# A new order of the delta turn on all engines, and a two-deep pipeline of batches in the first stage

### Which function is being tuned?

```python
# x: (8, 512, 256); 8 heads of 128; nh = 2
q = l2norm(silu(conv(x @ Wq))) / sqrt(128)
k = l2norm(silu(conv(x @ Wk)))                 # two keys per token
v = silu(conv(x @ Wv))                         # two values per token
beta = 2 * sigmoid(x @ Wb)
g = -exp(A_log) * softplus(x @ Wa + dt_bias)
def step(state, inp):
    q_t, k_t, v_t, b_t, g_t = inp
    state = state * exp(g_t)[..., None, None]
    for j in range(2):
        kj = k_t[:, j]
        corr = einsum('bhk,bhkv->bhv', kj, state)
        u = (v_t[:, j] - corr) * b_t[:, j][..., None]
        state = state + einsum('bhk,bhv->bhkv', kj, u)
    return state, einsum('bhk,bhkv->bhv', q_t, state)
o = scan(step)
o = o * rsqrt(mean(o * o) + 1e-5) * norm_w * silu(x @ Wg)
out = o @ Wo
```

### Which lines change?

In the first stage TensorE turns batch b + 1 before it makes the gate columns of batch b, in a second pair of banks (the unused half of `ps_tab`); VectorE takes the moments of batch b + 2, then the remainder of b, then the normalised rows of b + 2; the load of b + 2 waits for the normalised rows of b in place of their turned copy. `gate_rows`, `root`, `rows_out` and `gates_out` hold the lines of the old loop.

In the delta stage K0, K1 and half of V0 of the next unit are projected in the turn before, the gate is projected early into a bank of `lev`, the turned output goes to `ob`, and the first `chain_u` of the next turn stands at the end of a turn. The masks of the inverse move from VectorE to ScalarE, the last one as one copy with the turned block; the sum of squares of the output moves into ScalarE's accumulation. Tables are loaded two units ahead. On VectorE the convolutions and `end_keys` are spread otherwise over the chain.

```diff
+        ps_x = [ps("t_ps_x", [P, 2, L]), ps_tab[:, 0:2, :]]
...
             def turn(b, par, more):
-                sp.wait_ge(s["t_xT"], b + 1)
+                sp.wait_ge(s["t_xn"], b + 1)
                 if more:
                     load_x(b + 2, par)
                 sp.wait_ge(s["t_xlo"], b + 2)
...
+            def turn_rows(b, par):
+                pe.wait_ge(s["t_xn"], b + 1)
+                for k in range(KD):
+                    for m in range(TT):
+                        mm = nc.tensor.transpose(ps_x[par][:, k, m * P:(m + 1) * P], xn[:, m, k * P:(k + 1) * P], cc["ident"])
+                mm.then_inc(s["t_tr"], 1)
...
+            turn_rows(0, 0)
+            with pe.Fori(0, B // 2 - 1) as pair:
...
+                    turn_rows(b + 1, 1 - par)
+                    gate_rows(b, par)
+            turn_rows(B - 1, 1)
+            gate_rows(B - 2, 0)
+            gate_rows(B - 1, 1)
...
+                    root(b + 2)
+                    rows_out(b + 1, 1 - par, pair + par)
+                    gates_out(b)
...
+            def moments(b, par, pair):
+                dve.wait_ge(s[f"t_x{par}"], 16 * pair + 16)
+                for m in range(TT - 1):
+                    V.bn_stats(stats[:, m, :], x[par][:, m, :])
+                ch.link(V.bn_stats(stats[:, TT - 1, :], x[par][:, TT - 1, :]))
+                V.memset(a_rec[:, 0, 0:1], 0.0)
+                for m in range(TT - 1):
+                    V.bn_aggr(mv[:, m, :], stats[:, m, :])
+                V.bn_aggr(mv[:, TT - 1, :], stats[:, TT - 1, :]).then_inc(s["t_mv"], 1)
+
+            def normed(b, par):
+                dve.wait_ge(s["t_std"], b + 1)
+                dve.wait_ge(s["t_tr"], b + 1)
+                ch.link(V.reciprocal(rstd[:], rstd[:]))
+                for m in range(TT):
+                    ins = V.tensor_scalar(xn[:, m, :], x[par][:, m, :], mv[:, m, 0:1], rstd[:, m:m + 1], ALU.subtract, ALU.mult)
+                ins.then_inc(s["t_xn"], 1)
+
+            def rest(b, par):
+                dve.wait_ge(s["t_xhi"], b + 1)
+                V.tensor_tensor(x_lo[par][:], ps_x[par][:], x_hi[par][:], ALU.subtract).then_inc(s["t_xlo"], 1)
...
+                    moments(b + 2, par, pair + 1)
+                    rest(b, par)
+                    normed(b + 2, par)
...
+        gate_b = lev[:, 1].rearrange("p c n -> p (c n)")
+        BANK = {K0: r[0][:], K1: r[1][:], V0: r[2][:], QB: r[3][:], V1: r[2][:], GB: gate_b}
+        TURN = {K0: 0, K1: 1, V0: 2, QB: 3, V1: 4}
+        PROJ = {K0: 0, K1: 1, V0: 2, GB: 3, QB: 4, V1: 5}
...
-                sp.wait_ge(s["d_bv"], 2 * u + 2)
-                tables(u + 1, 1 - par)
...
+                sp.wait_ge(s["d_bv"], 2 * u + 4)
+                tables(u + 2, par)
...
+                        mm = M.matmul(lev[0:C, e, p, 0:C], last[h, 0, p, :], last[h, 1, p, :], start=True, stop=True)
...
             def chain_u(u, par, c):
                 if c == 0:
-                    pe.wait_ge(s["d_oT"], u + 1)
...
-                    pe.wait_ge(s["d_qg"], made)
                     pe.wait_ge(s["d_at"], made)
-                    pe.wait_ge(s["d_on"], u + 1)
                 pe.wait_ge(s["d_us"], NC * u + c + 1)
                 if c < NC - 1:
                     M.matmul(chn[:, 2, :], kend[(q + 2) % QN][:, c, :], us[:], start=True, stop=True).then_inc(s["d_ds"], 1)
                 dst = ob[:, c // 2, :]
+                if c == 0:
+                    pe.wait_ge(s["d_qg"], u + 1)
+                    pe.wait_ge(s["d_oT"], u + 1)
                 mm = M.matmul(dst, at[(q + 2) % QN][:, c, :], us[:], start=(c % 2 == 0), stop=False)
                 if ready is not None:
-                    have_mask(u, ready)
+                    ready()
...
-                if own:
-                    pe.wait_ge(s["d_qsq"], u + 1)
-                    project(u, par, K1)
-                chain_u(u, par, 0)
-                if own:
-                    pe.wait_ge(s["d_bv"], 2 * u + 1)
-                    project(u, par, V0, (0,))
+                if own or inverse:
+                    project(u, par, V0, (1,))
                 chain_s(u, q, 0, made)
                 if own:
-                    project(u, par, V0, (1,))
+                    project(u, par, GB, (0,))
                 chain_ks(u, q, 1)
+                if own:
+                    project(u, par, GB, (1,))
+                chain_u(u, par, 1)
...
+                chain_s(u, q, 4, made, (lambda: have_inverse(u, own)) if inverse else None)
                 if inverse:
                     nu_small(u, o)
+                chain_ks(u, q, 5)
+                if own:
+                    pe.wait_ge(s["d_kend"], 2 * u + 4)
+                    pe.wait_ge(s["d_ksq"], 2 * u + 2)
+                    transposes(qtr_b, lambda m: qT[:, m * P:(m + 1) * P], TT, s["d_qtr"])
+                if inverse:
+                    have_mask(u, 0)
                 chain_u(u, par, 5)
-                if own:
-                    pe.wait_ge(s["d_gate"], u + 3)
-                    spread_end(u + 1)
-                chain_s(u, q, 5, made, 0 if inverse else None)
                 if inverse:
                     un_small(u)
+                chain_s(u, q, 5, made)
+                if own:
+                    pe.wait_ge(s["d_conv"], 5 * u + 6)
+                    spread_end(u + 1)
+                    spread_read(u + 1)
                 chain_ks(u, q, 6)
                 if own:
-                    pe.wait_ge(s["d_conv"], 5 * u + 6)
-                    spread_read(u + 1)
+                    if hp * QN + q == H - 1:
+                        pe.wait_ge(s["d_x"], 32 * b + 64)
+                    pe.wait_ge(s["d_wlo"], u + 2)
+                    pe.wait_ge(s["d_at"], u + 2)
+                    project(u + 1, 1 - par, K0, (0,))
                 if inverse:
                     have_U(u, 0)
                     have_copy(u, 0)
...
                     nu_mid(u, o)
                 chain_s(u, q, 6, made)
                 if own:
+                    project(u + 1, 1 - par, K0, (1,))
                     spread_start(u + 1)
                 if inverse:
                     have_mask(u, 1)
...
                 chain_u(u, par, 7)
                 if own:
                     pe.wait_ge(s["d_silu"], 5 * u + 7)
+                    pe.wait_ge(s["d_exp"], 3 * u + 5)
+                    transposes(vtr_b[0], lambda c: keys(vT)[:, c, :], HC, s["d_vtr"])
                     pe.wait_ge(s["d_exp"], 3 * u + 6)
-                    transposes(vtr_b[0], lambda c: keys(vT)[:, c, :], HC, s["d_vtr"])
-                chain_s(u, q, 7, made)
-                if own:
-                    transposes(vtr_b[1], lambda c: keys(vT)[:, HC + c, :], HC, s["d_vtr"], lambda: have_U(u, 1))
-                elif inverse:
-                    have_U(u, 1)
+                    transposes(vtr_b[1], lambda c: keys(vT)[:, HC + c, :], HC, s["d_vtr"])
+                chain_s(u, q, 7, made, (lambda: have_U(u, 1)) if inverse else None)
                 if inverse:
                     nu_last(u, o)
                 if own:
-                    pe.wait_ge(s["d_kend"], 2 * u + 4)
-                    pe.wait_ge(s["d_ksq"], 2 * u + 2)
-                    transposes(qtr_b, lambda m: qT[:, m * P:(m + 1) * P], TT, s["d_qtr"])
-                    if hp * QN + q == H - 1:
-                        pe.wait_ge(s["d_x"], 32 * b + 64)
-                    pe.wait_ge(s["d_wlo"], u + 2)
-                    pe.wait_ge(s["d_at"], u + 2)
-                    project(u + 1, 1 - par, K0, (0,))
+                    pe.wait_ge(s["d_qsq"], u + 2)
+                    project(u + 1, 1 - par, K1, (0,))
                 if inverse:
                     have_copy(u, 1)
-                    have_mask(u, 2)
-                if own:
-                    project(u + 1, 1 - par, K0, (1,))
+                if own:
+                    project(u + 1, 1 - par, K1, (1,))
                 if inverse:
                     un_last(u)
+                if own:
+                    pe.wait_ge(s["d_bv"], 2 * u + 3)
+                    project(u + 1, 1 - par, V0, (0,))
                 pe.wait_ge(s["d_on"], u + 2)
                 for m in range(TT):
-                    mm = M.transpose(chn[:, m, :], on[:, m, :], ident)
+                    mm = M.transpose(ob[:, m, :], on[:, m, :], ident)
                 mm.then_inc(s["d_ot"], 1)
+                if inverse:
+                    chain_u(u + 1, 1 - par, 0)
...
+            def mask_small(u):
+                act.wait_ge(s["d_nu"], NLV * u + 1)
+                A(parity(nu0)[:, :, :, SM:2 * SM], lev[:, :, :, 0:SM], ACT.Copy, scale=levels[:, 0, 0:1]).then_inc(s["d_nus"], 1)
...
+            def copy_last(u):
+
+                act.wait_ge(s["d_nu"], NLV * u + 3)
+                ap = lev[:, 0, :, 0:C]
+                both = bass.AP(tensor=ap.tensor, offset=ap.offset, ap=[list(ap.ap[0]), [HC * P + C, 2], [P, HC], [1, C]])
+                A(last[:], both, ACT.Copy, scale=-1.0).then_inc(s["d_Tc"], 1)
...
```

(163 more changed lines are left out.)

128 lines of the change are left out of this document (43 added, 85 removed).

### What does the profiler show before the change?

How to read it: one execution, slowest core, us unless ns; L and a number is a source line. 1 busy time by engine, 2 the same in 40 slices (tenths; PEclk the granted TensorE clock), 3 DMA queues, 4 the chain that set the end, 5 groups by cost and what they waited for, 6 DMA issues and landing times. The chain is left out here.

```text
span 4405.5 us, 108341 instructions
## 1 busy us (share of the span) xinstructions
PE 3908.8 (89%) x38383; PEld 3237.2 (73%) x38383; DVE 2930.5 (67%) x7506; ACT 2141.5 (49%) x5597; POOL 1579.3 (36%) x2836
## 2 busy tenths in 40 slices
PE   5688888888989988888998769979999999999979
PEld 5477777777777777777777668857777777777768
DVE  4577777777767777777777444456776776676655
ACT  3355555555555555555555234344444444444344
POOL 0466666666666666656666200000000000000000
PEclk9999999999999999999999689989999999999989
DMA  4333333233333333333332232121111111111021
GB/s 159 93 80 86 83 80 90 80 81 98 84 93 82 81 93 80 87 83 80 89 80 80 59 134 86 40 82 47 52 43 42 52 48 37 52 48 47 11 69 34
DMA packets 543102, 322.34 MB, mean 73 GB/s; under 512 B 251600, under 2 KB 500944, under 8 KB 540880
## 3 DMA queue, kind: packets, MB, share of 16 engines
q1 hardware_dynamic: 542544, 315.17, 24.8%
HBM read 230.98 MB, written 83.99 MB: 71 GB/s over the span
## 5 line engine op out<-in xcount | busy, mean ns | idle before, releaser
L972 DVE SCALAR_TENSOR_TENSOR g_conv<-g_r,g_taps,g_conv 128x511 f32<-128x511 f32 (+2 forms) x961 | 697.4, 741 | 90.3 <-ACT g_conv L851 80.3
L855 ACT ACTIVATE g_us<-g_chn 128x128 f32<-128x128 f32 x528 | 146.4, 277 | 741.2 <-PE g_chn L668 740.2
L2030 ACT ACTIVATE a_pr<-a_pr,a_low 128x128 f32<-128x128 f32 (+3 forms) x512 | 286.5, 560 | 394.1 <-DVE a_low L2175 378.1
L2330 POOL TENSOR_TENSOR a_dg<-a_const,a_fl 128x384 fp32r<-128x384 f32 x32 | 26.4, 826 | 1154.2 <-DVE a_fl L2182 1154.2
L560 PE MATMUL g_r<-g_x_hi,g_w_hi 128*128 128x512 f32 x770 | 364.8, 474 | 79.6 <-DVE g_nu L992 67.8
L2175 DVE CUSTOM_DVE_ANT_0 a_pr<-a_sc,a_bias 128x128 f32<-128x128 f32 (+3 forms) x512 | 242.0, 486 | 192.4 <-issue 174.0
L560 PE MATMUL g_r<-g_x_hi,g_w_lo 128*128 128x512 f32 x770 | 308.1, 400 | 0.0
L560 PE MATMUL g_r<-g_x_lo,g_w_hi 128*128 128x512 f32 x770 | 305.2, 396 | 0.0
L1858 PE MATMUL a_out<-a_pt,a_v 128*128 128x512 f32 (+3 forms) x1024 | 297.2, 433 | 0.9 <-DVE a_oT L2195 0.9
L668 PE MATMUL g_chn<-g_R,g_U 128*128 128x128 f32 x924 | 229.8, 334 | 72.1 <-DVE g_U L998 64.7
L1165 POOL TENSOR_TENSOR g_gsum<-g_tab,g_const 128x512 fp32r<-128x512 f32 x65 | 67.9, 1044 | 628.3 <-DMA g_tab<-tab_d 628.2
(11 more groups left out here) (367 smaller groups left out, 11674.7 us busy)
## 6 DMA issues: line engine op xcount, KB each, us to landing
g_w_raw<-w_heads SPq DMA_DIRECT2D x66, 768.0 KB, 4.7
lower_d<-g_L SPq DMA_DIRECT2D x64, 512.0 KB, 3.4
g_U<-upp_d SPq DMA_DIRECT2D x64, 512.0 KB, 5.7
a_w<-w_groups SPq DMA_DIRECT2D x32, 640.0 KB, 4.4
oT_d<-g_oT SPq DMA_DIRECT2D x67, 256.0 KB, 5.6
g_T<-low_d SPq DMA_DIRECT2D x64, 256.0 KB, 3.7
g_T<-low_d SPq DMA_DIRECT2D x128, 128.0 KB, 4.1
f_oT<-oT_d SPq DMA_DIRECT2D x8, 2048.0 KB, 9.4
```

The source lines that it names most:

```text
L972: ins = V.scalar_tensor_tensor(out=y[:, k:L], in0=x[:, 0:L - k], scalar=tap, in1=y[:, k:L], op0=ALU.mult, op1=ALU.add)
L2030: A(pr[g % 2][:, i, 0:width(i)], pr[g % 2][:, i, 0:width(i)], ACT.Exp, scale=-1.0, bias=low[g % 2][:, i:i + 1], accum_out=tot[g % 2][:, i: ...
```

### How long did it take before?

| what | value |
|---|---|
| time, median of 3 runs | 4420.04 us (4418.19 to 4425.27) |
| the profiled execution's own time | 4407.28 us |
| its span | 4405.5 us |
| busy over the span | TensorE 3908.8, VectorE 2930.5, ScalarE 2141.5, GpSimd 1579.3 us |
| first stage's batches, 20 to 90 us | TensorE 37.70, VectorE 33.96, ScalarE 21.76 us busy of 70 |
| delta stage, 160 to 2495 us | TensorE 2080.69, VectorE 1672.67, ScalarE 1265.89, GpSimd 1438.53 us busy of 2335; granted clock 0.94 |
| the stages behind, 2800 to 4405 us | TensorE 1504.91 us busy of 1605; granted clock 0.97 |

### What was predicted before the run?

The prediction took TensorE to bound the delta stage, busy 2080.69 of 2335 us. From 4420 us it took 115 us for waits and 35 us for the clock, giving 4270 us, between 4165 and 4400.

### Faster or slower?

The edit saved 3.0% of the run time.

The changed kernel takes 4290.66 us (median of 4 runs, 4276.14 to 4296.66), the kernel before 4422.66 us beside it: a ratio of 0.9698, 95% interval 0.9671 to 0.9724, so 132 us less.

The account below looks back on a forecast made before the run.

Parts of the forecast that it names:

- About 115 of 148 us of TensorE's named waits go: Delta stage: waits for the inverse's last mask (67.8 us), U's small correction (64.7) and turned output (15.3) shrink by about 115 us.
- I count nothing for the early table: Delta stage: loading tables two units ahead frees GpSimd early, but it then waits for the key norms; counted as nothing.
- The clock term: Delta stage: fewer holes raise TensorE's granted clock from 0.94; full clock worth at most 140 us, a quarter taken, 35 us.
- The first stage gives 0 to 10 us: First stage: load still issued behind the previous batch's store, so the loop stays about 9.5 us a batch; gain 0 to 10 us.
- The way to a slower kernel: Delta stage: in-order ScalarE's added masks and squares delay chain copies 1 us a turn, nothing gained elsewhere: 4485 us; slower 0.11.

### Why was the prediction right, and where it missed?

The main cause of the 132 us is that two parts of the change work together in the delta stage: the new order puts work in front of TensorE's waits, and the tables loaded two units ahead keep GpSimd from being late for it. (VectorE writes R for each step of the chain, U, the inverse that TensorE multiplies R with, S, the chain's state, and L, the block to be inverted, for which GpSimd makes a decay product out of the tables.) With the tables loaded late again, the rest of the change took 4386.88 us against 4419.02 us before (0.73% less); with the early tables alone the old kernel took 4402.02 us against 4423.28 us (0.51% less); both together give 3.02%. So some 1.8%, about 79 us, belong to neither part by itself; each ratio is known to 0.2 to 0.3%. What the order on TensorE and what the move of masks and squares from VectorE to ScalarE give by themselves no run separates.

- **The time, 4270 us forecast, was 4290.66 us**, inside 4165 to 4400. The gain was 132 us where 150 had been summed. That these lie so close is in part luck: the waits gave about half of what was summed for them, the first stage's 15.6 us and the clock more than was summed, and all of it hung on the early table, counted at nothing: without it the same order gave 32 us.
- **"About 115 of 148 us of TensorE's named waits go": right, but it isn't what the idle time lost.** The wait for the last mask fell from 67.8 to 36.2 us, those for the correction of U (64.7) and for the turned output (15.3) went: 112 us. But TensorE's idle time in the stage fell only from 260.19 to 203.43 us, by 57. The term was mis-sized by leaving out new waits: 39.1 us at the changes of batch, because K0, the projection of the next batch's first key, is now made before its rows have landed, and 55.0 us for the first copy of S, which was 24.0. The second comes with the early tables: it was 71.8 us with these alone in the old kernel, and 23.5 us in the new order with the tables late. Covers are real, though: with the wait for the last mask moved ahead of half a projection, the wait grew from 36.2 to 93.0 us and the kernel took 4324.87 us, 34 us more; with the half projection in front of the step that needs U moved behind it, 4336.37 us, 46 us more.
- **"I count nothing for the early table" failed.** The reasoning was that GpSimd exchanges the wait for the table for a wait for the key norms, and it does, 609 us for 512 us. But the sum of the waits doesn't say when the work behind them ends. With the table late, GpSimd's decay product was late 35 times for VectorE's L (96.1 us, up to 6.2), R stood behind L on VectorE, and TensorE waited 91.9 us for R in place of 13.3: 96 us in the time. In the old order VectorE had waited 64.9 us for the same product, yet R of that step stood ahead of L, and TensorE waited 2.2 us for R:

```profile
DVE g_L L1031 <- POOL g_dm L1202: 64.9, 41, 3.5
...
PE g_chn L668 <- DVE g_R L1015: 2.2, 6, 0.4
```

- **The clock term, 35 us, came out at about 43 us.** The same products took 2096.66 us of TensorE before and 2054.02 us after, at a granted clock of 0.94 and 0.96; with the table late it was 2130.01 us at 0.92. The timeline of the kernel after shows a fall and the rise behind it:

```profile
1465.10 0.69 PE L644 MATMUL g_lev<-g_nu,g_T 32*32 32x16 f32 x62
...
1466.85 0.93 PE L650 MATMUL g_lev<-g_T,g_nu 32*32 32x16 f32 x27 [0.96 <-issue]
1467.71 0.80 PE L718 MATMUL g_chn<-g_us,g_kend 128*128 128x128 f32 x2
...
1470.86 0.63 PE L604 MATMUL g_r<-g_x_lo,g_w_hi 128*128 128x512 f32 x1
...
1474.09 0.39 PE L604 MATMUL g_r<-g_x_lo,g_w_hi 128*128 128x512 f32 x1
```

  One projection matmul (L604, 512 columns) takes 0.63 us at 1470.86 and 0.39 us at 1474.09. Before the fall TensorE ran 32-row matmuls and stood 0.96 us. The Trainium skill, "TensorE: Matmul & The Clock Gate", section "What's actually happening", has two states of TensorE's clock, 1.2 and 2.4 GHz, with nothing between. The trace agrees: these modelled lengths differ by 0.24 us, about what 512 columns cost more at 1.2 than at 2.4 GHz (0.43 against 0.21 us, an estimate from the page's two frequencies).
- **"The first stage gives 0 to 10 us": the loop came as said, its worth isn't settled.** The load is still issued behind the store of the batch before, so a batch takes 8.93 us in place of 9.72 and waits 4.5 us for its load. The delta stage then starts 15.6 us earlier, more than the 10. Yet with the first stage of before put back the kernel took 4264.68 us, no more than with the pipeline (4290.66, and 4288.45 when run again). In the profiled executions, which took the same time (4289.15 and 4288.36 us), the wait for the next batch's rows is 23.0 us without the pipeline and 39.1 us with it, which gives the 16 us back; why those loads land later isn't shown, and whether the pipeline costs time in all stays open.
- **The way to a slower kernel didn't come.** It was that ScalarE, with three masks and the squares of the output more in its queue, would delay the chain's copies by 1 us a turn. TensorE waited 14.9 us in all for those copies (2.3 us before), and 36.2 us, never more than 0.6 us at once, for ScalarE's copy of the last mask.

### What carries over to other kernels?

An engine that only swaps one wait for another isn't thereby off the path: follow what comes out of it and ask when its result is wanted, above all after the wanting side has been moved forward. Parts of a reordering can be worth little apart and much together, so test each part by taking it out of the finished kernel as well as by putting it alone into the old one. And when work is pulled ahead, look for the loads that this work now needs earlier, and for what the other engines run at the place where it now stands.

### What did the runs show of the hardware?

Idle time on TensorE cost more than its length: with the table late, 44 us more idle time came with 76 us more busy time for the same products, at a granted clock of 0.92 against 0.96. But the clock doesn't follow the sum of idle time: with TensorE's wait for the last mask moved ahead of half a projection, TensorE was idle longer (2294.50 less 2041.13, 253 us in place of 203) at the same 0.96, and the kernel before, idle for 260 us, ran at 0.94:

```profile
142.50:2437.00 2294.50, 2041.13 (x28646) 1714.65 (x28646) 1631.35 (x3302) 1363.14 (x4197) 1438.49 (x2624) 0.96 0.32 86
```

What decides between them no run here shows. The length of the single waits doesn't sort them: apart from one of 32 us at the start of each, the longest was 5.4 us in the kernel with the moved wait and 4.0 us in the kernel before.

A small instruction of VectorE could take long while GpSimd worked. One case in the kernel after, with what TensorE waited for behind it:

```profile
1346.25 4.47 DVE L1173 SCALAR_TENSOR_TENSOR g_qden<-g_ssq,g_floor 128x4 f32<-128x4 f32 x1
...
1349.66 1.04 POOL L1204 TENSOR_TENSOR g_gsum<-g_tab,g_const 128x512 fp32r<-128x512 f32 x1
...
1351.30 0.28 DVE L1071 COPY g_S<-g_chn 128x128 f32<-128x128 f32 x1
...
1351.63 0.80 PE L703 MATMUL g_chn<-g_S,g_kT 128*128 128x128 f32 x2 [3.99 <-DVE g_S L1071]
```

The 128x4 instruction takes 0.15 us at its shortest and took 4.47 us here, until 1350.72 us; GpSimd's product ended at 1350.70 us. In this kernel it took more than 0.5 us in 46 of 64 turns, and each time it ended within 0.03 us of the end of an instruction of GpSimd. Its 64 executions took 44.3 us in the kernel before, 91.2 with the early tables alone, 82.7 in the kernel after and 43.2 with the tables late again; TensorE's wait for the first copy of S behind it was 24.0, 71.8, 55.0 and 23.5 us. That GpSimd's work holds the instruction up is read from these ends; no run moves GpSimd's products alone.
